# Last stage of a two-layer attention and feed-forward kernel: products and maxima in pairs, silu released by the gate product, the input's integers made on GpSimd, the residual added by TensorE

### What is the reference?

```python
def _act_fake_quant(x, clip_factor):
    scale = jax.nn.sigmoid(clip_factor) * jnp.max(jnp.abs(x)) / QMAX
    return jnp.clip(_ste_round(x / scale), -QMAX - 1.0, QMAX) * scale
...
xq = _act_fake_quant(x, clip_x[0])
gate = jnp.einsum('bsh,ih->bsi', xq, _weight_fake_quant(w_gate))
up = jnp.einsum('bsh,ih->bsi', xq, _weight_fake_quant(w_up))
h = _act_fake_quant(jax.nn.silu(gate) * up, clip_down[0])
return jnp.einsum('bsi,hi->bsh', h, _weight_fake_quant(w_down))
...
x = x + _L1_ffn_ref(_layernorm(x, axis=-1), L1_ffn_clip_x, L1_ffn_clip_down, L1_ffn_w_gate, L1_ffn_w_up, L1_ffn_w_down)
```

### What does the change do?

- First pass, DVE: three products of two chunks each (1,024 columns) and three maxima of two chunks each replace six and six. The up channels' scale is no longer multiplied in there but in the later rounding of h, per channel. The last chunk's 64 missing channels are zero weights.
- PSUM: gate has two one-chunk buffers, up two two-chunk buffers. The silu waits for the gate product alone.
- The input's rounding, clamp and shift move from ACT, DVE and ACT to three POOL instructions of 1,024 columns. POOL also divides x by the output's column scale, in place.
- The maximum across partitions is spread by two TensorE transposes with two DVE instructions between them, in place of a POOL instruction.
- Second pass: ACT rounds five chunks one by one and DVE the sixth; TensorE begins every output sum with a float32 product of a scaled identity and x; DVE's scaling writes x, and POOL's adds are gone.

```diff
+            for z in (m.gate_w, m.up_w):
+                c.link(nc.gpsimd.memset(z[:, :, INNER:IB * P], 0.0))
...
-        ps_g = [ctx.enter_context(nc.psum_tensor(f"d_g{i}", [P, S], F32)) for i in range(RING)]
-        ps_u = [ctx.enter_context(nc.psum_tensor(f"d_u{i}", [P, S], F32)) for i in range(RING)]
+        ps_g = [ctx.enter_context(nc.psum_tensor(f"d_g{i}", [P, S], F32)) for i in range(2)]
+        ps_u = [ctx.enter_context(nc.psum_tensor(f"d_u{i}", [P, 2, S], F32)) for i in range(2)]
...
-            c.link(nc.gpsimd.memset(h_top[:], 0.0))
-            pool.wait_ge(topped, 1)
-            nc.gpsimd.partition_all_reduce(tops[:, 0, 1:2], tops[:, 0, 0:1], P, RED.max).then_inc(spread, 1)
...
-            def step(t):
-                for half in range(2):
-                    wait(pool, outs, t.times(2, half + 1))
-                    here = m.x_sb[:, bass.ds(t.times(TB, 2 * half), 2), :]
-                    nc.gpsimd.tensor_tensor(here, here, scaled[:, half], ALU.add).then_inc(added, 1)
-
-            steps(pool, step, B, 2, 0, 0)
+
+            def quantise(b):
+                y = y_sb[:, b * TB:(b + 1) * TB, :]
+                nc.gpsimd.tensor_scalar(y, y, step_size[:, 0, 1:2], MAGIC,
+                                        ALU.mult, ALU.add).then_inc(rounded, 1)
+                pool.wait_ge(rounded, b + 1)
+                nc.gpsimd.tensor_scalar(y, y, MAGIC + QMAX, MAGIC - QMAX - 1, ALU.min, ALU.max).then_inc(clamped, 1)
+                pool.wait_ge(clamped, b + 1)
+                wait(pool, turned, DC * b)
+                nc.gpsimd.tensor_scalar(q[:], y, -MAGIC, None, ALU.add).then_inc(shifted, 1)
+
+            def share(b):
+                here = m.x_sb[:, b * TB:(b + 1) * TB, :]
+                nc.gpsimd.tensor_tensor(here, here, out_step[:].unsqueeze(1).broadcast_to([P, TB, D]), ALU.mult).then_inc(shares, 1)
+
+            pool.wait_ge(scales, 2)
+            for b in range(B):
+                quantise(b)
+                if b == 0:
+                    pool.wait_ge(shares, 1)
+                if b >= 1:
+                    share(b - 1)
+            share(B - 1)
 
...
-            def round_in(t):
-                here = y_sb[:, bass.ds(t.times(TB), TB), :]
-                nc.scalar.activation(here, here, ACT.Identity, bias=magic[:, 0:1], scale=step_size[:, 0, 1:2]).then_inc(rounded, 1)
-
-            def shift_in(t):
-                wait(act, clamped, t.times(1, 1))
-                wait(act, turned, t.times(DC))
-                nc.scalar.activation(q[:].rearrange("p t d -> p (t d)"), y_int[:], ACT.Identity, bias=magic[:, 1:2]).then_inc(shifted, 1)
...
-            def store_in(t):
+            def store_in(t, k):
                 wait(act, products, t.times(IB, -IB))
-                for k in range(DC):
-                    wait(act, turned, t.times(DC, k + 1))
-                    nc.scalar.activation(qT[:, t.slot, k, :], ps_t[k][:].rearrange("p t d -> p (t d)"), ACT.Copy).then_inc(stored, 1)
+                wait(act, turned, t.times(DC, k + 1))
+                nc.scalar.activation(qT[:, t.slot, k, :], ps_t[k][:].rearrange("p t d -> p (t d)"), ACT.Copy).then_inc(stored, 1)
 
             def silu_of(t, i):
-                rows = SIZES[i]
-                wait(act, products, t.times(IB, i + 1))
-                wait(act, hidden, t.times(IB, i + 1 - RING))
-                nc.scalar.activation(silu[0:rows, i % RING, :], ps_g[i % RING][0:rows, :], ACT.Silu, scale=gate_step[0:rows, i:i + 1]).then_inc(silus, 1)
+                wait(act, gated, t.times(IB, i + 1))
+                if i % 2 == 0:
+                    wait(act, hidden, t.times(PAIRS, i // 2 - 1))
+                turn = t.times(IB, i) if isinstance(t.it, int) else t.o * IB + i
+                nc.scalar.activation(silu[:, turn % 4, :], ps_g[i % 2][:], ACT.Silu, scale=gate_step[:, i:i + 1]).then_inc(silus, 1)
...
+                    if i in STORE_AFTER and t.plus(1).inside():
+                        store_in(t.plus(1), STORE_AFTER.index(i))
...
-                for rows, lo, hi in PARTS:
-                    here = part(h_sb, rows, lo, hi, t)
-                    nc.scalar.activation(here, here, ACT.Identity, bias=magic[0:rows, 0:1],
-                                         scale=step_size[0:rows, 1, 1:2]).then_inc(h_rounded, 1)
+                for i, rows in enumerate(SIZES[:DVE_ROUNDS]):
+                    here = part(h_sb, rows, i, i + 1, t)
+                    nc.scalar.activation(here, here, ACT.Identity, bias=magic[0:rows, 0:1], scale=h_step[0:rows, i:i + 1]).then_inc(h_rounded, 1)
...
+
+            def spread(i):
+
+                dve.wait_ge(top_turned, 2 * i + 1)
+                nc.vector.tensor_reduce(tops[0:1, i, 1:2], ps_t[0][0:1, 0, :], AX.X, ALU.max).then_inc(top_wide_ready, 1)
+                dve.wait_ge(top_wide_ready, 2 * i + 1)
+                nc.vector.tensor_copy(top_wide[:], tops[0:1, i, 1:2].broadcast_to([1, P])).then_inc(top_wide_ready, 1)
+                dve.wait_ge(top_turned, 2 * i + 2)
+
...
-            def clamp_in(t):
-                wait(dve, rounded, t.times(1, 1))
-                wait(dve, shifted, t.times(1))
-                nc.vector.tensor_scalar(y_int[:].rearrange("p (t d) -> p t d", d=D), y_sb[:, bass.ds(t.times(TB), TB), :], MAGIC + QMAX, MAGIC - QMAX - 1, ALU.min, ALU.max).then_inc(clamped, 1)
-
-            def hide(t, i):
-                rows = SIZES[i]
-                wait(dve, silus, t.times(IB, i + 1))
-                nc.vector.scalar_tensor_tensor(h_sb[0:rows, t.n, i * S:(i + 1) * S], ps_u[i % RING][0:rows, :], up_step[0:rows, i:i + 1],
-                                               silu[0:rows, i % RING, :], ALU.mult, ALU.mult).then_inc(hidden, 1)
-
-            def largest(t, i):
-                rows = SIZES[i]
-                wait(dve, hidden, t.times(IB, i + 1))
-                nc.vector.tensor_reduce(h_top[0:rows, i, bass.ds(t.times(1), 1)], h_sb[0:rows, t.n, i * S:(i + 1) * S], AX.X, ALU.max,
+            def hide(t, k):
+                turn = (t.n if isinstance(t.it, int) else t.o) * PAIRS + k
+                wait(dve, silus, t.times(IB, 2 * k + 2))
+                wait(dve, products, t.times(IB, 2 * k + 2))
+                nc.vector.tensor_tensor(h_sb[:, t.n, 2 * k * S:(2 * k + 2) * S].rearrange("p (i s) -> p i s", s=S), ps_u[turn % 2][:],
+                                        silu[:, 2 * (turn % 2):2 * (turn % 2) + 2, :], ALU.mult).then_inc(hidden, 1)
+
+            def largest(t, k):
+                wait(dve, hidden, t.times(PAIRS, k + 1))
+                nc.vector.tensor_reduce(h_top[:, bass.ds(t.times(1), 1), 2 * k:2 * k + 2].rearrange("p o i -> p (o i)"),
+                                        h_sb[:, t.n, 2 * k * S:(2 * k + 2) * S].rearrange("p (i s) -> p i s", s=S), AX.X, ALU.max,
...
+                        hide(t, k)
+                    if k >= 1 and t.inside():
+                        largest(t, k - 1)
+                    if k == 0 and t.plus(-1).inside():
+                        largest(t.plus(-1), PAIRS - 1)
+
+            dve.wait_ge(scales, IN_SCALES)
+            nc.vector.reciprocal(out_step[:], m.col_scale[:, DC:2 * DC, :].rearrange("p k d -> p (k d)")).then_inc(shares, 1)
+            steps(dve, step, B, 2, 0, 1)
...
+            c.link(nc.vector.tensor_reduce(h_tops[:], h_top[:].rearrange("p b i -> p i b"), AX.X, ALU.max))
+            c.link(nc.vector.tensor_tensor(h_tops[:], h_tops[:], h_step[:], ALU.mult))
+            nc.vector.tensor_reduce(tops[:, 1, 0:1], h_tops[:], AX.X, ALU.max).then_inc(topped, 1)
+            spread(1)
...
+            c.link(nc.vector.tensor_scalar(h_step[:], h_step[:], step_size[:, 1, 1:2], None, ALU.mult))
             assert c.n == H_SCALES
+            nc.vector.tensor_scalar(per_step[:], m.ident32[:], step_size[:, 1, 1:2], None, ALU.mult).then_inc(scales, 1)
+            dve.wait_ge(shares, B + 1)
+            nc.vector.tensor_scalar(out_step[:], m.col_scale[:, DC:2 * DC, :].rearrange("p k d -> p (k d)"), step_size[:, 1, 0:1],
+                                    None, ALU.mult).then_inc(scales, 1)
+            dve.wait_ge(scales, H_SCALES + 2)
...
-                wait(dve, added, t.times(2, half - 1))
-                nc.vector.tensor_tensor(scaled[:, half], ps_o[half][:].rearrange("p (k d) -> p k d", d=D),
+                nc.vector.tensor_tensor(m.x_sb[:, bass.ds(t.times(TB, 2 * half), 2), :], ps_o[half][:].rearrange("p (k d) -> p k d", d=D),
                                         out_step[:].unsqueeze(1).broadcast_to([P, 2, D]), ALU.mult).then_inc(outs, 1)
 
+            def round_last(t):
+                here = part(h_sb, SIZES[DVE_ROUNDS], DVE_ROUNDS, IB, t)
+                nc.vector.tensor_scalar(here, here, h_step[0:SIZES[DVE_ROUNDS], DVE_ROUNDS:IB], MAGIC, ALU.mult, ALU.add).then_inc(last_rounded, 1)
+
             def integers(t):
 
+                round_last(t)
...
+                turn = (t.n if isinstance(t.it, int) else t.o) * PAIRS + i // 2
```

(104 more changed lines are left out.)

### What did one profiled run look like?

The page is one execution under the profiler, slowest core; times in us unless marked ns, Lnnn a source line. Parts: engine busy times, 40 slices in busy tenths (PEclk is TensorE's granted clock), DMA queues, the critical chain, the costliest instruction groups (busy, mean ns, idle before and its releaser), DMA issues. The chain is left out here.

```text
span 1063.1 us, 19682 instructions
## 1 busy us (share of the span) xinstructions
PE 843.7 (79%) x6110; PEld 497.2 (47%) x6110; DVE 817.7 (77%) x1506; ACT 643.3 (61%) x1208; POOL 416.9 (39%) x384
## 2 busy tenths in 40 slices
PE   0178999999999984789988698499999997267566
PEld 0044555555555532355555453376666665122233
DVE  4676888888888785577888654648888888869887
ACT  4145877877877763656664264765555547268680
POOL 4734666667667110344454300333333330000056
PEclk9998999999999985899999889598998998579877
DMA  9335444444434300000000020000000000000013
GB/s 311 84 83 146 93 94 96 97 87 95 103 83 95 72 1 1 1 1 1 1 0 1 15 77 7 1 1 2 2 1 0 0 1 1 1 0 1 0 41 118
DMA packets 109573, 48.14 MB, mean 45 GB/s; under 512 B 73272, under 2 KB 104632, under 8 KB 109512
## 3 DMA queue, kind: packets, MB, share of 16 engines
q1 hardware_dynamic: 43464, 43.19, 14.4%
q10 hardware_dynamic: 66048, 4.20, 3.8%
HBM read 34.26 MB, written 12.58 MB: 44 GB/s over the span
## 5 line engine op out<-in xcount | busy, mean ns | idle before, releaser
L566 ACT ACTIVATE probs<-ps_exp,tile_scale 128x512 f32<-128x512 f32 x320 | 209.6, 683 | 84.6 <-PE ps_exp L627 80.8
L374 DVE TENSOR_REDUCE rowmax<-ps_max 128x2 f32<-128x256 f32 (+3 forms) x256 | 199.6, 806 | 26.3 <-PE ps_max L611 25.2
L609 PE MATMUL ps_max<-ks,qs 96*128 96x384 f16 (+3 forms) x512 | 132.0, 315 | 59.6 <-DMA ks<-scratch 52.5
L626 PE MATMUL ps_exp<-qs,ks 98*128 98x384 f16 (+3 forms) x512 | 137.7, 309 | 8.4 <-ACT probs L566 8.2
L1074 POOL TENSOR_TENSOR square<-relu 128x512 f32<-128x512 f32 x64 | 77.1, 1208 | 100.0 <-ACT relu L1042 95.7
L1594 ACT ACTIVATE gate_sb<-c_g,a_t 128x128 f32<-128x128 f32 x256 | 73.2, 369 | 62.0 <-PE c_g L1788 61.7
L611 PE MATMUL ps_max<-mask_qk,ident 128*128 128x128 bf16 x512 | 105.3, 228 | 0.0
L627 PE MATMUL ps_exp<-mask_kq,ident 128*128 128x128 bf16 x512 | 98.0, 223 | 0.0
L609 PEld LDWEIGHTS ps_max<-ks,qs 96*128 96x128 f16 x512 | 51.1, 101 | 93.8 <-issue 51.8
L640 PE MATMUL ps_out<-probs,vs 128*32 128x512 f32 (+3 forms) x1024 | 90.9, 450 | 2.6 <-issue 1.5
L626 PEld LDWEIGHTS ps_exp<-qs,ks 98*128 98x128 f16 x512 | 50.7, 99 | 89.5 <-issue 41.7
(11 more groups left out here) (341 smaller groups left out, 1944.4 us busy)
## 6 DMA issues: line engine op xcount, KB each, us to landing
scratch<-parts SPq DMA_DIRECT2D x32, 256.0 KB, 2.0
qs<-scratch SPq DMA_DIRECT2D x64, 128.0 KB, 3.4
c_sb<-in_ctx SPq DMA_DIRECT2D x8, 512.0 KB, 8.8
x_sb<-in_x SPq DMA_DIRECT2D x8, 512.0 KB, 8.8
vs<-in_ctx ACTq DMA_DIRECT2D x32, 128.0 KB, 3.9
ks<-scratch SPq DMA_DIRECT2D x32, 128.0 KB, 3.5
ks<-scratch SPq DMA_DIRECT2D x64, 64.0 KB, 3.3
out<-x_sb SPq DMA_DIRECT2D x8, 512.0 KB, 2.9
```

The costliest lines, as they stand in the source:

```text
L374: nc.vector.tensor_reduce(rowmax[:, t.slot2, :].rearrange("p (g i) -> p g i", i=QB)[:, 2 * h:2 * h + 2, i], ps_max[n % 2][:, :, 0:P * (i + ...
L566: nc.scalar.activation(probs[:, prob_slot(t, e), :], ps_exp[e % 2][:], ACT.Exp, scale=tile_scale[:, t.slot:t.slot + 1]).then_inc(exp_done, 1)
L609: nc.tensor.matmul(o, qs[0:MAX_AT, t.slot, g, P * i:P * (i + 1)], ks[0:MAX_AT, t.slot, g, 0:P * (i + 1)], start=True, stop=False)
L626: nc.tensor.matmul(o, ks[:, t.slot, g, P * j:P * (j + 1)], qs[:, t.slot, g, P * j:POS], start=True, stop=False)
```

### What were the times without the change?

| What | Before |
|---|---|
| median of three runs | 1061.0 us |
| profiled execution: its time, its span | 1064.79 us, 1063.1 us |
| first pass: first gate product, end of the last maximum | 937.95 us, 1006.22 us |
| ... DVE busy from 957 to 989 us; ACT, PE | 32.0 of 32 us; 27.3, 25.7 us |
| ... POOL busy from 941 to 989 us | 0.0 us |
| second pass: first output product, end of the last POOL add | 1013.22 us, 1059.49 us |
| granted TensorE clock, 957 to 989 us; 1007 to 1019; 1030 to 1041 | 1.00; 0.54; 0.74 |

### What was predicted before the run?

The prediction took DVE to bound the first pass and TensorE the second; -9, +2 and -6 us summed to about 13 us faster, 1048 us, with 1036 to 1065 us in 8 of 10 cases.

### Faster or slower?

New time over old: 0.9967, so close to no change.

The changed kernel takes 1056.71 us, median of 17 runs (1054.84 to 1060.89); the kernel before takes 1059.83 us, also over 17 runs. The ratio is 0.9967, 95% interval 0.9952 to 0.9981: a real gain of about 3 us where 13 were forecast. The time lies inside the range of 1036 to 1065 us and within 0.5% of the time before, for which the forecast gave a chance of 0.13; the gain is a quarter of the forecast one.

What follows compares the result with a forecast made beforehand.

Steps and rivals of the forecast that it cites:

- Start, forecast nearly even: Before the first pass: the longer chain to the new scales is nearly repaid, since the old all-reduce began 2.1 us late.
- First pass, forecast 9 us less: First pass: DVE bounds, three pairs take 7.0 us a batch instead of 8.1, saving about 9 us over eight batches.
- the condition: First pass: POOL (GpSimd) keeps up, its four instructions taking 5 to 6.5 us a batch, hidden under DVE's 7.0.
- Between the passes, forecast 2 us more: Between the passes: transposes, extra small DVE instructions and five separate roundings lengthen the chain by some 2 us.
- Second pass, forecast 5 us less for its products: Second pass: TensorE bounds at 4.9 us a batch instead of DVE at 6; eight batches give about 5 us back.
- The mis-sized term: Second pass: four float32 products of 256 columns cost 1.4 us a batch, each half of a 512-column one's 0.68 us.
- The end, forecast 1.3 us less: End of the second pass: dropping the last POOL add saves 1.3 us.
- The rival named in the prediction: First pass: one-input POOL passes cost like two-input ones, POOL sets 9.6 us a batch, about 1069 us; chance of slower 0.17.

### Why was the prediction wrong in size?

The direction held, the size did not: 3.1 us were gained, 13 forecast. Term by term, in the order of the stage:

- **Start, forecast nearly even: even, but partly by luck.** The new way of spreading the maximum across partitions did win back the old one's late start: from the maximum to the first rounding the chain shrank by 1.5 us. That the first batch's three input passes, now on POOL, stand ahead of the first product was counted as nothing: they took 5.3 us until TensorE's first turning, where ACT, DVE and ACT had taken 3.3. The first gate product moved by +0.4 us.
- **First pass, forecast 9 us less: the mechanism was right, one price was wrong.** DVE does get by with 6.8 us a batch instead of 8.1 (7.0 were forecast). But the condition, that GpSimd keeps up with 5 to 6.5 us, failed. Two of its three one-input passes took 1.04 and 1.12 us, within the 0.9 to 1.3 us estimated; the third, a lone addition, took 2.77 us. So GpSimd took 7.4 us a batch and set the later part of the pass, in which DVE waited 2.1 us; the pass shrank by 6.3 us. With GpSimd's division of x left out, it shrank by 8.4. With that addition written as a multiplication by one and an addition, it took 1.05 us, and the pass shrank by 9.2 us, the forecast term.
- **Between the passes, forecast 2 us more: right,** 2.2 us.
- **Second pass, forecast 5 us less for its products: wrong, and the main cause of the small gain.** That GpSimd's adds slowed DVE and that TensorE would bound was right: without the adds DVE's two integer passes took 1.81 and 1.01 us instead of 2.88 and 2.08, and TensorE was busy for 46.26 of 46.30 us. The mis-sized term is the price of the float32 identity products: 1.4 us a batch forecast, each as half of a recorded float32 instruction of 512 columns. A product in float32 is two such instructions, as the count of that row already said (128 in an earlier stage with 64 products), and four products cost 2.15 us by their starts. With 3.4 us for the 24 output products TensorE needs 5.5 us a batch, not 4.9. DVE's period before was 6.0 us, but the old pass took 44.1 us and not eight times that, since its last batch ended with TensorE's 3.5 us alone; eight batches of 5.5 us are as long. (The forecast's own 6 and 4.9 us would give nearly 9 us over eight batches; its 5 is what 44.1 less eight times 4.9 leaves.) The pass took 46.3 us, 2.2 more. Some 2.3 us fall in its first batch: its first two rounds of products took 5.05 us (starts at 1004.14 and 1009.19) where two take 2.77 later, at a granted clock of 0.51 (1004.1 to 1009.4 us), near the lower level of 1.2 GHz, after 9.2 us in which TensorE did little. The forecast had taken full clock throughout, and set it against an old pass that had a slow beginning of its own (0.54 from 1007 to 1019 us).
- **The end, forecast 1.3 us less: right,** 1.5 us, with the last GpSimd add gone.

What shows the main cause: with the identity products, and with them x, left out the second pass took 35.0 us instead of 46.3 and the kernel 1044.73 us; with bf16 products of the same shape in their place, 35.7 us and 1047.32 us. In both, DVE sets 4.27 us a batch. So the float32 form of these products costs some 11 us, and the 10 us by which the forecast missed are 7.2 in this pass and 2.7 in the first.

The rival named in the prediction, GpSimd at 9.6 us a batch because all its passes cost as much as a two-input one, came a third true: one of the three passes did (2.77 us against 2.36), and the kernel stayed faster.

On the four passes of a float32 product, the Trainium skill, "FP8 and Floating Point Precision", section "TensorE Precision Notes", counts "4 passes through PE array" for true FP32. The trace shows two instructions and not the passes in them; its times agree roughly, 0.54 us by starts for the float32 product of 256 columns and 0.12 us for the bf16 one, a factor of 4.5.

On GpSimd, the Trainium skill, "GPSIMD Engine Reference", section "Elementwise — side-by-side cycle accounting", gives 1.03 cycles per element for k up to 2 (read here as the operations on an element) and about 2.6 for a product of two inputs; as an estimate, at the 1.2 GHz that it reckons with, 0.9 and 2.2 us for 1,024 columns. Minimum with maximum (1.04 us), multiplication with addition (1.05 and 1.12 us) and the product (2.36 us) lie 0.1 to 0.2 us above; the lone addition, 2.77 us, does not agree, nor the addition with a maximum, 3.63 us, and there the measurement decides.

### What carries over to other kernels?

When work moves to another engine, price each instruction from a row of that engine with the same operations and types, not with the same size alone: one of three like passes cost 2.6 times the others, and that one set the pass. Before TensorE is given "one more product", count the instructions per product in a row of the same type: a float32 product was two, and cost 4.5 times a bf16 one (0.54 and 0.12 us). And when another engine becomes the bound, compare whole passes and not only periods: DVE's 6.0 us a batch had made a pass of 44.1 us, and TensorE's 5.5 us, which all eight batches spend, made 44.3 and a slow first batch on top. Nothing was left to gain until the products became cheaper.

### What did the runs show of the hardware?

- GpSimd's one-input instructions of 1,024 float32 columns cost 1.04 us (minimum with maximum), 1.05 to 1.12 us (multiplication with addition), 2.77 us (addition alone) and 3.63 us (addition with maximum). The type of the output made no difference (2.77 us to bf16, 2.78 us to float32). Why the operations decide isn't shown by any run.
- TensorE kept a granted clock of 1.00 through waits of 0.75 us in every 4.27 us, and 0.93 over that whole second pass, its slow beginning included. The second pass of the kernel before, with waits of 0.7 to 2.5 us between batches and a slow beginning of its own, had 0.79.
- GpSimd's work slowed some of DVE's instructions and not others. In the kernel before, DVE's first integer pass over h (2,560 columns, bf16 out) took 2.88 us beside GpSimd's adds and 1.82 us ahead of them; in the changed kernel its float32 products and maxima of 1,024 columns took 1.21 us each both while GpSimd worked (at 951 us) and after it was done (at 987 us). Why isn't shown.
